# A buffer of its own for the clearing's zeros, and the first edge unit's compares ahead of the last counts

## The edit

Three things. The zeros for clearing move from `hT` (3200 columns) into a buffer `clear` of 800 columns, which also takes the place of `row_zeros`, so ScalarE no longer waits for all 25 panels to be cleared before it writes the key product into `hT`. ScalarE does the first unit's square and first compare after 36 of its 48 counts. VectorE does `find_same(0)` ahead of the wait for the counts, `merge(0)` between the two turnings, and unit 1 (`find_same(1)`, `merge(1)`) after the gate table; TensorE turns the counts right after spreading the keys of units 0 and 1, ahead of everything else of them.

```diff
+COUNTED_FIRST = 36
+        clear = nc.alloc_sbuf_tensor_at("clear", [P, 800], F32, offset=-(-nc.sbuf_base // 32) * 32)
+        sb("clear_room", [P, 544])
         oh = sb("oh", [P, 8, P])
-        zeros, row_zeros, order = hT[:, 0, :], ohF[:, 0:256], ohF[:, 512:1024].bitcast(BF16)
+        zeros, row_zeros, order = clear[:, :], clear[:, 0:256], ohF[:, 512:1024].bitcast(BF16)
# SyncE
-            sp.wait_ge(sem("pads_set"), 6)
# ScalarE
             def edge_units(first, end):
-                square_first(first)
-                find_first(first)
+                if first > 0:
+                    square_first(first)
+                    find_first(first)
...
                     i = h * (T - 1) + k
+                    if i == COUNTED_FIRST:
+                        square_first(0)
+                        find_first(0)
                     last = nc.scalar.activation(seen[:, i, 0:b - a], level[:, a:b], ACT.Relu, ...)
             last.then_inc(sem("count_steps"), 1)
-            act.wait_ge(sem("keys_ready"), KEYS_FOR[0])
             edge_units(ASIDE[0], ASIDE[1])
...
             edge_units(ASIDE[1], ASIDE[2])
-            act.wait_ge(sem("zeroed"), T)
             take_linearT(0, CH, hT, colb[:, 0:2])
# VectorE
             V.memset(zeros, 0.0).then_inc(sem("pads_set"), 1)
-            V.memset(row_zeros, 0.0).then_inc(sem("pads_set"), 1)
...
             unpack_keys(0)
+            find_same(0)
             dve.wait_ge(sem("count_steps"), 2)
             V.tensor_copy(counts_of[:, :, 0], sums_of[:, :, 0])
             V.tensor_tensor(counts_of[:, :, 1:T - 1], ..., ALU.subtract).then_inc(sem("counted"), 1)
-            edge_units(0, 2)
             dve.wait_ge(sem("turned_counts"), 1)
...
             V.scalar_tensor_tensor(most, most_i, 2.0, second, ALU.mult, ALU.add).then_inc(sem("counted"), 1)
+            merge(0)
             dve.wait_ge(sem("turned_counts"), 2)
...
             V.tensor_scalar(reached, steps, 1.0, None, ALU.add).then_inc(sem("written_by"), 1)
+            find_same(1)
+            merge(1)
+            dve.wait_ge(sem("unit_ready"), 2)
             for r in range(2, 5):
                 sort_round(r)
# TensorE
-            def edge_units(first, end, between=None):
+            def edge_units(first, end, between=None, before=None):
                 spread_keys(first)
                 spread_keys(first + 1)
+                if before is not None:
+                    before()
                 for n in range(first, end):
...
-            def turn_counts(i):
-                if i != 1:
-                    return
+            def turn_counts():
                 pe.wait_ge(sem("counted"), 1)
...
-            edge_units(ASIDE[0], ASIDE[1], between=turn_counts)
+            edge_units(ASIDE[0], ASIDE[1], before=turn_counts)
```

## The program it belongs to

```python
# layer 0: weighted sum over edges, and a mixing of all nodes
h = xn @ L0_gnn_weight
gnn0 = segment_sum(edge_weight[:, None] * h[dst], src, 3125)
K = xn @ W_qk[1] + b_qk[1]; sm = softmax(K, axis=nodes)      # the "keys' product"
lam = sm.T @ (xn @ W_v + b_v); mix0 = (xn @ W_qk[0] + b_qk[0]) @ batchnorm(lam)
x = x + gnn0 + mix0
x = x + expert_layer(layernorm(x))                            # 32 experts, top 1
# layer 1: three rounds of mean over edges, a second mixing, two experts
for l in range(3):
    agg = segment_sum(h[src], dst, n) / deg
    h = relu(agg @ W_agg[l] + h @ W_self[l] + b_hid[l])
```

## The kernel as it stood

| what | value |
|---|---|
| time, median of 3 runs | 2111.7 us (2108.76 to 2114.56) |
| span of the profiled execution | 2109.7 us |
| busy: TensorE / VectorE / ScalarE / GpSimd | 1794.9 / 1328.3 / 826.3 / 1012.2 us |
| the 391 scatters (GpSimd, line 516) | 606.3 us busy, 237.9 us idle before them |
| VectorE busy from 15 to 26 us, 26 to 31.3, 31.3 to 52.2, 52.2 to 66.2 | 10.27, 0.00, 15.98, 13.55 us |

### Profiler output for the unedited kernel

How to read it: one execution, slowest core, us unless ns; L and a number is a source line. 1 busy time by engine, 2 the same in 40 slices (tenths; PEclk the granted TensorE clock), 3 DMA queues, 4 the chain that set the end, 5 groups by cost and what they waited for, 6 DMA issues and landing times. The chain is left out here.

```text
span 2109.7 us, 31755 instructions
## 1 busy us (share of the span) xinstructions
PE 1794.9 (85%) x10221; PEld 1432.8 (68%) x10221; DVE 1328.3 (63%) x3776; ACT 826.3 (39%) x2696; POOL 1012.2 (48%) x913
## 2 busy tenths in 40 slices
PE   3566868899889996885968999999999989997997
PEld 2442647778778885774756677776777768874765
DVE  7988858799988885874456344445322256663454
ACT  8430665789866664620423211112222221112121
POOL 0666688888877778004674233332333335540000
PEclk8578678777789998865988999999999999998999
DMA  9999942522289997905874322221322213321000
GB/s 322 363 364 361 311 75 1 127 2 2 2 234 346 344 346 211 330 16 158 252 182 84 106 91 92 96 99 61 103 91 96 99 63 125 110 79 53 16 19 20
DMA packets 233750, 308.68 MB, mean 146 GB/s; under 512 B 88350, under 2 KB 162754, under 8 KB 233595
## 3 DMA queue, kind: packets, MB, share of 16 engines
q1 hardware_dynamic: 123306, 262.03, 35.9%
q0 software_dynamic: 65504, 14.80, 8.6%
q10 hardware_dynamic: 44784, 29.93, 4.7%
HBM read 179.35 MB, written 127.33 MB: 145 GB/s over the span
## 5 line engine op out<-in xcount | busy, mean ns | idle before, releaser
L516 POOL DMA_INDIRECT adj<-edgeF x391 | 606.3, 1551 | 237.9 <-issue 112.6
L2039 PE MATMUL bank<-hparts,count_ring 128*128 128x512 f32 x1875 | 535.7, 423 | 5.9 <-issue 3.6
L562 POOL CAST count_ring<-xT 128x640 fp32r<-128x640 f16 x375 | 277.9, 741 | 473.3 <-PE bank L2039 435.8
L2039 PEld LDWEIGHTS bank<-hparts,count_ring 128*128 128x128 f32 x1875 | 343.9, 190 | 92.4 <-issue 16.2
L1791 PE MATMUL bank<-rows,xT 128*128 128x256 f32 x1250 | 283.3, 390 | 37.4 <-DVE xT L1162 37.4
L1791 PEld LDWEIGHTS bank<-rows,xT 128*128 128x128 f32 x1250 | 243.2, 196 | 77.3 <-DVE xT L1162 38.3
L1681 PE MATMUL key_banks<-ident,edgeF 128*128 128x128 f32 x832 | 163.3, 378 | 112.0 <-DVE accF L995 56.8
L1681 PEld LDWEIGHTS key_banks<-ident,edgeF 128*128 128x128 f32 x832 | 153.6, 285 | 128.9 <-DVE accF L995 71.0
L995 DVE SCALAR_TENSOR_TENSOR accF<-key_banks,edgeF,oh 128x128 bf16<-128x128 f32 (+6 forms) x272 | 157.1, 640 | 24.8 <-ACT accF L708 17.9
L694 ACT ACTIVATE gF<-key_banks,edgeF 128x1024 bf16<-128x1024 f32 x96 | 101.6, 1110 | 67.4 <-PE bank L1701 65.2
L775 ACT ACTIVATE accF<-hT 128x128 f16<-128x128 f32 x325 | 98.2, 305 | 69.6 <-DMA hT<-adj 69.6
(11 more groups left out here) (448 smaller groups left out, 3128.5 us busy)
## 6 DMA issues: line engine op xcount, KB each, us to landing
adj<-hT SPq DMA_DIRECT2D x25, 3200.0 KB, 30.0
xT<-adj_c SPq DMA_DIRECT2D x75, 800.0 KB
hT<-adj SPq DMA_DIRECT2D x26, 1600.0 KB
vals<-adj SPq DMA_DIRECT2D x24, 1600.0 KB
adj_c<-accF ACTq DMA_DIRECT2D x125, 160.0 KB
xs_d<-oh SPq DMA_DIRECT2D x14, 512.0 KB, 5.8
xT<-in_L_ffn_W SPq DMA_DIRECT2D x112, 64.0 KB
accF<-xs_d ACTq DMA_DIRECT2D x56, 128.0 KB
```

The costliest lines, as they stand in the source:

```text
L516: pool.indirect_dma_start(adj, bass.IndirectOffsetOnAxis(ap=idx[:, u:u + 1], axis=0), sums[:, u, :], None, compute_op=ALU.add).then_inc(se ...
L562: nc.gpsimd.tensor_copy(count_ring[:, a:b], counts[:, k % 2, a:b]).then_inc(sem("chunks"), 1)
L2039: last = mm(o, count_ring[:, d * P:(d + 1) * P], hparts[:, d, :], start=d == 0, stop=d == T - 1)
```

## On the chip

New time over old: 1.0029, so close to no change.

The kernel after the change takes 2118.66 us (median of 19 runs, 2114.05 to 2124.79), the kernel before beside it 2112.56 us (19 runs): ratio 1.0029, 95% interval 1.0021 to 1.0037. It is slower by some 6 us, 0.3%. The profiled execution went from a span of 2109.7 to one of 2115.8 us.

A forecast was written before the change was run, and what follows sets the result against it. VectorE was taken to bound the kernel where the change acts, with GpSimd's scatter waiting for it. The sort starts 6.5 us later, 1.5 comes back behind unit 9 and 5 us remain: 2117 us, range 2107 to 2124.

The forecast's parts named there:

- Main cause: The new order on VectorE takes away the overlap of unit 1's compares (5.0 us) with TensorE's 5.5 us reply for unit 0.
- The memset: VectorE's 2.73 us memset of zeros shrinks by three quarters, worth 1.3 of 2.3 us if the edges land in time.
- The filled wait: The reordering fills VectorE's 5.62 us wait for the counts.
- The delay of the sort: VectorE's sort starts 6.5 us later than 52.24, after one idle reply until 43 and another of 4 to 5.5 us.
- The way from the sort to the end: The later sort shifts unit 9, where GpSimd's scatter runs dry, then the end; 1.5 us comes back, 5 us remain.
- the gain behind unit 9: Behind unit 9, 1.5 us comes back, as the clearing ends and the adds land sooner there.
- The key product and the gate table: TensorE's key product was not held by the clearing, so nothing there; the gate table, 5 us earlier, buys little.

## Review

### Why the prediction was right on the outcome, and where its steps were off

The forecast was 2117 us against 2111.7 (5 us slower); the measured medians are 2118.66 against 2112.56 (6.1 us slower, 0.29%, with an interval of 0.21 to 0.37% that reaches over the 0.3% at which the forecast parted its outcomes). The main mechanism was right, some steps were not. That the size came out within 1.1 us is in part luck: the sum put the delay of VectorE's sort 2.3 us too low and gave back 1.0 us too much behind unit 9, and 1.9 us that it did not have were won on the way between.

**Main cause: right.** The forecast said that the new order takes away the overlap of VectorE's compares with TensorE's work. It does: the change makes VectorE wait twice for TensorE with nothing to do. (A reply is here the stretch in which TensorE spreads the next keys and sums a unit; it is empty when VectorE idles meanwhile.) Before it, VectorE compared unit 1 while TensorE spread the next keys and summed unit 0, and its waits for the two sums were 0.55 and 2.35 us. The second of them, before the change:

```profile
46.91 0.16 DVE L1004 TENSOR_TENSOR wB<-wB 128x1 f32<-128x1 f32 x1 [2.35 <-PE bank L1701]
```

Afterwards it stands idle for unit 0's sums (6.58 us), then does the gate table and unit 1's compares while TensorE has nothing to do (8.87 us idle), then stands idle again for unit 1's sums (6.22 us). Moving the one line that compares unit 1 back into the first of these waits brought the start of VectorE's next round of sorting (the first `MAX8` behind these waits, "the sort" from here on) from 61.02 to 52.78 us and the time to 2109.55 us, ratio 0.9981 (0.9967 to 0.9996) to the kernel before, against 1.0029 without the move. Giving ScalarE its old order instead left the sort at 60.85 us and the ratio at 1.0029 (1.0016 to 1.0043). The Trainium skill, in "Trainium Architecture — The Big Picture", section "What this means for kernel authors", says that the engines are independent, and that a matmul on TensorE does not block a copy on VectorE unless a semaphore is put between them. The trace agrees: VectorE stood still where its order of work put the wait for TensorE's sums, and the same work in another order saved 8.2 us at the sort.

**The memset: right in size.** The smaller memset of zeros at the start was to save 1.3 us; the first step on the edges came 1.23 us sooner, held there by the edges' landing.

**The filled wait: wrong.** The forecast said that the first unit's compares, put ahead of the counts, fill VectorE's 5.62 us wait for them. They did not: VectorE now waits 5.06 us for ScalarE's square of unit 0 (which waits for the keys) and 1.36 us more for the counts, which ScalarE finishes later for it, 6.42 us in all against 5.62 for the counts and 0.69 for the square before. The sum itself had carried these idle stretches, so the time did not suffer from the wording.

**The delay of the sort: too small.** The forecast gave 6.5 us (6.8 by its own last step, 59 us against 52.24), the trace shows 8.78. VectorE's two empty waits were 5.8 us (from 37.2 to 43) and 4 to 5.5 us in the sum, after TensorE's replies before the change; they were 6.58 and 6.22. Part of it is TensorE's clock. The granted clock while TensorE spread the keys that come ahead of unit 1's sums was 1.00 before the change and 0.50 after it, which is 2.4 and 1.2 GHz, and the spread took 2.05 us and then 3.78 us. Before the change:

```profile
42.68 2.05 PE L1681 MATMUL key_banks<-ident,edgeF 128*128 128x128 f32 x16
```

From the windows of TensorE (stretch, its length, busy us, granted clock, DMA share, GB/s), first before, then after the change:

```profile
42.70:44.80 2.10, 2.10 (x18) 1.00 1.03 390
```

```profile
53.20:57.00 3.80, 3.78 (x17) 0.50 1.03 408
```

Before the change TensorE came to that spread straight from 5.3 us of work; after it, from 8.87 us of idling. The clock is not the loss, though: with unit 1's compares moved forward this spread took 3.78 us as well, and the loss was gone. The other part of the miss is the first compares, which began at 29.52 instead of the 28.6 forecast: the sum had the first unit's keys spread at 27.5, and ScalarE's square, which waits for them, began at 28.39.

**The way from the sort to the end: right in its first part, short in its second.** The scatter waits for unit 9, as forecast: it arrived 6.9 us later. Of the 8.78 us at the sort 1.9 had been won back on the way there. Some of it shows in VectorE's waits between the sort and unit 9, 21.1 us in all instead of 22.5; the granted clock of that stretch was 0.78 on average instead of 0.71. With the new orders but the zeros still in `hT` it was 0.73 and nothing was won back (9.73 us at the sort, 10.11 at unit 9). The cause was not tried. The forecast then gave back 1.5 us behind unit 9, because the clearing would be over. That happened, but was lost again: from unit 9 to unit 10 took 16.06 us instead of 17.90, and then unit 14 was not ready, and GpSimd waited 2.62 us for it and started it 6.4 us later than before. The sum stopped at the first place where the scatter ran dry; VectorE's chain, through the key product and the softmax, had a second one with no more than 2.6 us of room (unit 14 ready at 303.36, started at 305.97). The term that was mis-sized is therefore the gain behind unit 9, 1.5 us in the sum and 0.5 us by unit 14 (6.9 to 6.4). Behind unit 14 a delay is no longer carried over to the microsecond: from that unit's first scatter to the last scatter of all it took 536.7 to 542.0 us in the profiles of the six kernels.

**The key product and the gate table: right.** Nothing came of taking the product from behind the clearing, nor of the sooner gate table: the first scatter started at 54.07 instead of 56.19 us, again released by a cleared panel. It started at 53.81 with only the zeros moved to their own buffer, at 56.24 with the new orders and the zeros still in `hT`: that gain is the buffer's, and the wait for unit 9 ate it.

**Not foreseen: a faster clearing.** The clearing ended 14 us sooner from the own buffer (last section). With only the zeros moved there and all orders as before the kernel took 2108.75 us, ratio 0.9994 (0.9981 to 1.0007), so even so no gain could be told.

### What to carry to other kernels

When two engines hand work to and fro, look at what each does while the other answers: putting something urgent first can leave a pair of empty replies that cost more than the wait it was to fill (here 12.8 us of empty replies in place of 2.9). Follow a delay along the whole of the consumer's timeline and note the room at each hand-over, not only at the first where it runs dry. An earlier start of a consumer bought nothing here, because a later hand-over (unit 9) was already late.

### What the runs showed of the hardware that was not expected

The same clearing (25 DMAs of 3.28 MB, each reading 800 columns of zeros) ran faster from the new buffer. The last panel was reported cleared at 251.8 us before the change and at 237.6 us after it; the two kernels with the zeros in `hT` lie at 251.1 and 251.8, the four with them in `clear` between 237.3 and 238.7. The windows from 50 to 200 us (columns: stretch, its length, busy us of each engine with its instructions, granted clock, DMA share, GB/s), first with only the zeros moved to `clear`, then with the new orders and the zeros still in `hT`:

```profile
50.00:200.00 150.00, 96.40 (x638) 62.81 (x638) 131.79 (x485) 47.35 (x82) 100.78 (x64) 0.72 1.10 383
```

```profile
50.00:200.00 150.00, 89.20 (x689) 62.27 (x690) 126.51 (x475) 51.59 (x87) 99.53 (x64) 0.73 1.09 363
```

All kernels with `clear` moved 383 or 384 GB/s there, both with `hT` 363. The two buffers lie at different places in SBUF; that the place is the cause, and which property of it, was not tried. The Trainium skill, in "Perfetto Trace Analysis", section "Engine Utilization", gives 358 GB/s of memory bandwidth as a core's share when both cores of a pair use the memory, and says that one core alone can pull more. The trace agrees: these stretches, which mostly write device memory from one core, moved 363 to 384 GB/s.

TensorE's clock did not follow from its last few microseconds of work alone. In the run with the compares of unit 1 moved forward TensorE went from 5.9 us of nearly unbroken work into its second spread, as before the change, and was still granted 0.50 there:

```profile
44.60:48.50 3.90, 3.90 (x18) 0.50 1.04 410
```

Nor does that row alone give the pace. TensorE's first spread after the change, from 24.60 to 28.40 us, took 3.80 us for 18 matmuls with 1.00 in the row, about as long as the 18 above with 0.50. So a stretch's clock has to be read from its own row, and the length of its matmuls beside it.
